# A fused graph layer: seven precomputed tiles in earlier chunks, and another order of VectorE's work

### What does this kernel compute?

```python
xn = _layernorm(x)
msgs = silu(concatenate([xn[src], edge_attr_64]) @ W + b)        # 106250 x 256
gnn = norm(segment_sum(msgs, dst, 6250)) * gamma + beta
q, k, v = split(xn @ Wqkv.T)                                     # 8 heads of 64; k, v normed per head
mix = (q @ (k.T @ v) / n) @ Wout.T + bout
x = x + gnn + mix
xf = _layernorm(x)
idx = argmax(xf @ router_w.T + router_b)
x = x + relu(relu(xf @ W1[idx] + b1[idx]) @ W2[idx] + b2[idx])
```

### What does the change do?

Seven of the 33 kept tiles move. Before, 21 stand in chunks 50 to 110 (every third) and 12 in chunks 122 to 170. After, 7 stand in chunks 36 to 48 (every second), 21 in chunks 50 to 110, and 5 in chunks 122, 128, 134, 140 and 146. The number of kept tiles and of gathers stays.

On VectorE, `c_pages` and `c_ranks` of a batch go from step 12 to step 13 and to the head of the chunk's work, `c_rows_bias` from step -1 to step 2, `c_moments` of the second norm from step 4 to step 5, and the addition of the windows (ADD_BLOCK) from 6 to 7 chunks after. The numbers are chunks after the batch's first one; a batch starts every 6 chunks. ScalarE's roots stay at steps 2 and 5. A small PSUM region goes from bank 6 to bank 7.

The rare part, which these inputs never enter, is written anew: one flag `rare_i` that all engines read after the main block, and inside it the old second flag, in place of two flags that are read one after the other. The experts' loop for the rare case is a short one of its own (`rerun_*`).

```diff
-KEPT_FIRST = 50
+KEPT_FIRST = 36
-KEPT_ALONE = 21
-KEPT_CHUNKS = [KEPT_FIRST + QUADS * i for i in range(KEPT_ALONE)]
-KEPT_CHUNKS += sorted([122 + 6 * b for b in range(9)] + [124 + 6 * b for b in (0, 3, 6)])
+KEPT_ALONE = 28
+KEPT_CHUNKS = [36 + 2 * i for i in range(7)] + [50 + QUADS * i for i in range(21)]
+KEPT_CHUNKS += [122 + 6 * b for b in range(5)]
...
-        after_region = banks[0:EXPERTS, 6, P:P + 2]
+        after_region = banks[0:EXPERTS, 7, P + 2:P + 4]
...
-            PLACE, COPY_WINDOW, ADD_BLOCK = 5, 4, 6
+            PLACE, COPY_WINDOW, ADD_BLOCK = 5, 4, 7
...
+                        b = batch_at(n, 13)
+                        if b is not None:
+                            c_pages(dve, b)
+                            c_ranks(dve, b, b)
                         s = supertile_at(n, -1)
                         if s is not None and s >= 1:
                             make_mask(s)
...
-                        b = batch_at(n, 12)
-                        if b is not None:
-                            c_pages(dve, b)
                         b = batch_at(n, 18)
                         if b is not None:
                             c_slots(dve, b, b)
-                        b = batch_at(n, 12)
-                        if b is not None:
-                            c_ranks(dve, b, b)
                         b = batch_at(n, 6)
                         if b is not None:
                             c_norm(dve, b, b)
-                        b = batch_at(n, -1)
-                        if b is not None:
-                            c_rows_bias(dve, b)
...
                         b = batch_at(n, 2)
                         if b is not None:
                             c_centre(dve, b, b)
+                            c_rows_bias(dve, b)
...
-                        b = batch_at(n, 4)
-                        if b is not None:
-                            c_moments(dve, b, b, 1)
                         b = batch_at(n, 16)
                         if b is not None:
                             c_offsets(dve, b)
+                        b = batch_at(n, 5)
+                        if b is not None:
+                            c_moments(dve, b, b, 1)
...
-            more = nc.values_load(more_i[0:1, 0:1], min_val=0, max_val=1)
-            with nc.If(more):
...
-            any_missed = nc.values_load(miss_i[0:1, 0:1], min_val=0, max_val=1)
-            with nc.If(any_missed):
...
+            rare = nc.values_load(rare_i[0:1, 0:1], min_val=0, max_val=1)
+            with nc.If(rare):
+                any_missed = nc.values_load(miss_i[0:1, 0:1], min_val=0, max_val=1)
+                with nc.If(any_missed):
```

More of the change, by code:

```diff
@@ L896, in program @@
             KEPT_INVERT = tuple(at + 1 for at in KEPT_ROOT)
-            assert KEPT_AVERAGE[0] < KEPT_ROOT[0] < KEPT_STATS[1] and KEPT_AVERAGE[1] < KEPT_ROOT[1] < KEPT_FIRST - 5
+            assert KEPT_AVERAGE[0] < KEPT_ROOT[0] < KEPT_STATS[1] and KEPT_INVERT[0] < KEPT_FIRST - 5 and KEPT_AVERAGE[1] < KEPT_ROOT[1] < KEPT_CHUNKS[KEPT_EARLY] - 6
             assert all((at - KV_AT) % 2 == 1 for at in KEPT_ROOT)
@@ L1137, in run_vector, with rerun_sync, rerun_pool @@
                     add_result(end - 1, q)
+            PAIRS_DONE = MAIN * HALF
+            ALL_PAIRS = ITERS * HALF
+            def rerun_sync(sp):
+                with sp.Fori(0, ALL_PAIRS) as u:
+                    sp.wait_ge(result_made, u + PAIRS_DONE)
+                    sp.dma_start(slot_rows[:, 0:2, :], slot_tiles[:, bass.ds(u * 2, 2), :]).then_inc(rows_landed[0], 16)
+            def rerun_pool(pool):
+                with pool.Fori(0, ALL_PAIRS) as u:
+                    pool.wait_ge(result_made, u + PAIRS_DONE + 1)
+                    pool.sem_inc(tick, 1)
+                    for a in range(2):
+                        pool.indirect_dma_start(out, bass.IndirectOffsetOnAxis(ap=node[:, a:a + 1], axis=0), result[:, a, :], None,
+                                                bounds_check=NT * P - 1, oob_is_err=False).then_inc(result_stored[0], 16)
+                pool.wait_ge(result_stored[0], 64 * MAIN + 32 * ALL_PAIRS)
@@ new lines, in rerun_tensor @@
+            def rerun_tensor(pe):
+                with pe.Fori(0, ALL_PAIRS) as u:
+                    pe.wait_ge(slots_normed, u + PAIRS_DONE + 1)
+                    pe.wait_ge(slots_t_made, u + PAIRS_DONE)
+                    for a in range(2):
+                        for k in range(KC):
+                            cols = slice(k * P, (k + 1) * P)
+                            ins = pe.transpose(banks[:, 0, a * D + k * P:a * D + (k + 1) * P], slot_xf[:, 0, a, cols], ident[:, :])
+                    ins.then_inc(slots_turned, 1)
+                    pe.wait_ge(slots_t_made, u + PAIRS_DONE + 1)
+                    pe.wait_ge(weights_picked, u + PAIRS_DONE + 1)
+                    pe.wait_ge(hidden_t_made, u + PAIRS_DONE)
+                    for k in range(KC):
+                        for a in range(2):
+                            ins = pe.matmul(banks[a * HID:(a + 1) * HID, 2, 0:P], weights[:, 0, a, k * HID:(k + 1) * HID],
+                                            slot_xt[:, 0, a, k * P:(k + 1) * P], start=(k == 0), stop=(k == KC - 1))
+                    ins.then_inc(hidden_summed, 1)
+                    pe.wait_ge(result_made, u + PAIRS_DONE)
+                    pe.wait_ge(chosen_spread, u + PAIRS_DONE + 1)
+                    for a in range(2):
+                        rows = slice(a * HID, (a + 1) * HID)
+                        pe.matmul(banks[:, 4 + a, 0:D], chosen_rows[rows, 0, :], b2_split[rows, :], start=True, stop=False)
+                    pe.wait_ge(hidden_t_made, u + PAIRS_DONE + 1)
+                    for a in range(2):
+                        rows = slice(a * HID, (a + 1) * HID)
+                        ins = pe.matmul(banks[:, 4 + a, 0:D], hidden_t[rows, 0, :], weights[rows, 0, a, KC * HID:PICK], start=False, stop=True)
+                    ins.then_inc(result_summed, 1)
@@ new lines, in rerun_scalar @@
+            def rerun_scalar(act):
+                with act.Fori(0, ALL_PAIRS) as u:
+                    act.wait_ge(result_summed, u + PAIRS_DONE)
+                    for a in range(2):
+                        expert = act.value_load(tile_expert[0:1, bass.ds(u * 2 + a, 1)], min_val=0, max_val=EXPERTS - 1)
+                        ins = act.copy(weights[:, 0, a, :], packs[:, bass.ds(expert, 1), :])
+                    ins.then_inc(weights_picked, 1)
+                    act.wait_ge(slots_turned, u + PAIRS_DONE + 1)
+                    act.wait_ge(hidden_summed, u + PAIRS_DONE)
+                    act.copy(slot_xt[:, 0, :, :], banks[:, 0, :].rearrange("p (a d) -> p a d", a=2)).then_inc(slots_t_made, 1)
+                    act.wait_ge(hidden_summed, u + PAIRS_DONE + 1)
+                    act.activation(hidden_t[:, 0, :], banks[:, 2, 0:P], ACT.Relu,
+                                   bias=b1_pairs[:, bass.ds(u, 1)]).then_inc(hidden_t_made, 1)
@@ new lines, in rerun_vector @@
+            def rerun_vector(dve):
+                with dve.Fori(0, ALL_PAIRS) as u:
+                    dve.wait_ge(rows_landed[0], (u + MAIN + 1) * 16)
+                    dve.wait_ge(slots_turned, u + PAIRS_DONE)
+                    for a in range(2):
+                        ins = dve.tensor_scalar(slot_xf[:, 0, a, :], slot_rows[:, a, 0:D], slot_rows[:, a, MEAN:MEAN + 1],
+                                                slot_rows[:, a, RSTD:RSTD + 1], ALU.subtract, ALU.mult)
+                    ins.then_inc(slots_normed, 1)
+                    dve.wait_ge(result_summed, u + PAIRS_DONE)
+                    dve.tensor_scalar(chosen_rows[:, 0, :], ones[:, :], chosen_pairs[:, bass.ds(u, 1)], None,
+                                      ALU.mult).then_inc(chosen_spread, 1)
+                    dve.wait_ge(result_summed, u + PAIRS_DONE + 1)
+                    dve.wait_ge(result_stored[0], u * 32 + 64 * MAIN)
+                    dve.tensor_copy(node[:, 0:2], slot_rows[:, 0:2, NODE])
+                    dve.scalar_tensor_tensor(out=result[:, 0:2, :], in0=banks[:, 4:6, 0:D], scalar=0.0, in1=slot_rows[:, 0:2, 0:D],
+                                             op0=ALU.max, op1=ALU.add).then_inc(result_made, 1)
@@ new lines, in program, with each_tile, _, load @@
+            rare = nc.values_load(rare_i[0:1, 0:1], min_val=0, max_val=1)
+            with nc.If(rare):
+                any_missed = nc.values_load(miss_i[0:1, 0:1], min_val=0, max_val=1)
+                with nc.If(any_missed):
+                    with nc.Block() as block:
+                        def each_tile(engine, body):
+                            with engine.Fori(0, NS) as s:
+                                with engine.Fori(0, TILES // 2) as pair:
+                                    for half in range(2):
+                                        body(s, pair, half, (s * (TILES // 2) + pair) * 2 + half)
+                        @block.sync
```

(120 more changed lines are left out.)

140 lines of the change are left out of this document (10 added, 130 removed).

### What does the profiler show before the change?

The page is one execution under the profiler, slowest core; times in us unless marked ns, Lnnn a source line. Parts: engine busy times, 40 slices in busy tenths (PEclk is TensorE's granted clock), DMA queues, the critical chain, the costliest instruction groups (busy, mean ns, idle before and its releaser), DMA issues.

```text
span 1250.6 us, 20792 instructions
## 1 busy us (share of the span) xinstructions
PE 1062.4 (85%) x6821; PEld 628.8 (50%) x6821; DVE 852.6 (68%) x2140; ACT 716.1 (57%) x998; POOL 916.7 (73%) x962
## 2 busy tenths in 40 slices
PE   7998999988999999996677897787898887863882
PEld 6874444444545545453344555455555554543551
DVE  5786777765666566565576777777788878884762
ACT  2245888877888878893244444444444444411872
POOL 7777777777777777777777777777777777752675
PEclk8997999999999999998888778888777778765997
DMA  9996666665555665555655555555555555468561
GB/s 297 371 328 189 174 176 196 175 169 164 166 165 170 181 175 171 162 144 175 160 144 156 162 146 153 156 152 156 155 151 154 152 154 159 156 167 211 182 193 39
DMA packets 145258, 219.04 MB, mean 175 GB/s; under 512 B 23333, under 2 KB 114733, under 8 KB 145152
## 3 DMA queue, kind: packets, MB, share of 16 engines
q0 software_dynamic: 45376, 122.14, 33.0%
q1 hardware_dynamic: 99776, 95.58, 27.6%
HBM read 181.19 MB, written 38.41 MB: 176 GB/s over the span
## 4 chain that ended last, share of the span: by engine, by line
PE 31%; POOL 30%; DVE 19%; issue 14%; DMA 4%; DVEq 0%; SPq 0%; POOLq 0%; ACT 0%; ACTq 0%
POOL msg L1321 28%; PE banks L1392 8%; PE banks L1497 4%; DVE msg L1637 4%; PE banks L1420 4%; PE banks L1429 4%; PE banks L1443 3%; POOL out L985 1%; DVE c_stats L515 1%; DMA out<-msg,node 1%; PE banks L1398 1%; DMA msg<-y_dram,src_i 1%; DVE node_work L581 1%; DVE node_work L563 1%; PE banks L1486 1%
## 5 line engine op out<-in xcount | busy, mean ns | idle before, releaser
L1321 POOL DMA_INDIRECT msg<-y_dram,src_i x778 | 750.2, 964 | 238.3 <-issue 234.0
L1637 DVE TENSOR_TENSOR msg<-msg,banks 128x1024 f32<-128x1024 f32 x210 | 255.9, 1219 | 223.3 <-DMA msg<-y_dram,src_i 114.1
L1984 ACT ACTIVATE msg<-msg 128x1024 f32<-128x1024 f32 x210 | 222.0, 1057 | 286.3 <-DVE msg L1637 283.3
L1392 PE MATMUL banks<-w_edge,attr_sb 64*128 64x256 f32 x1680 | 276.2, 453 | 118.0 <-DVE msg L1637 117.7
L1392 PEld LDWEIGHTS banks<-w_edge,attr_sb 64*128 64x128 f32 x1680 | 166.2, 210 | 210.0 <-issue 97.3
L1443 PE MATMUL banks<-node_rows 128*128 128x512 f32 x392 | 191.3, 610 | 0.0
L1420 PE MATMUL banks<-msg,mask 128*32 128x256 f32 x1680 | 152.9, 440 | 0.0
L1443 PEld LDWEIGHTS banks<-node_rows 128*128 128x128 f32 x392 | 69.7, 191 | 75.6 <-issue 71.6
L1984 ACT ACT_TABLE_LOAD x79 | 101.4, 1283 | 1.4
L1429 PE MATMUL banks<-window,place_mask 128*128 128x256 f32 x280 | 89.0, 447 | 0.0
L985 POOL DMA_INDIRECT out<-msg,node x64 | 63.7, 996 | 32.2 <-issue 16.5
(11 more groups left out here) (240 smaller groups left out, 1494.0 us busy)
## 6 DMA issues: line engine op xcount, KB each, us to landing
attr_sb<-in_attr SPq DMA_DIRECT2D x140, 192.0 KB
msg<-y_dram,src_i POOLq DMA_INDIRECT x778
sorted_in<-empty_row SPq DMA_DIRECT2D x16, 650.0 KB
msg<-sorted_in SPq DMA_DIRECT2D x16, 520.0 KB, 4.1
node_rows<-xt_dram SPq DMA_DIRECT2D x49, 128.0 KB, 4.3
y_dram<-msg SPq DMA_DIRECT2D x12, 512.0 KB, 6.8
xt_dram<-acc SPq DMA_DIRECT2D x12, 512.0 KB, 8.8
node_work<-xt_dram SPq DMA_DIRECT2D x15, 384.0 KB, 3.7
```

The costliest lines, as they stand in the source:

```text
L1321: pool.indirect_dma_start(msg[:, c, g, :], None, y_dram, bass.IndirectOffsetOnAxis(ap=src_i[:, n * GROUPS + g:n * GROUPS + g + 1], axis=0) ...
L1392: ins = pe.matmul(banks[:, a, g * D:(g + 1) * D], attr_sb[rows, s % 2, k, g, :], w_edge[rows, :], start=True, stop=not last_kept)
L1637: dve.tensor_tensor(m, m, banks[:, 0:2, :], ALU.add).then_inc(msg_added, 1)
L1984: act.activation(msg[:, c, :, :], msg[:, c, :, :], ACT.Silu).then_inc(silu_done, 1)
```

### How fast was the old version?

| what | value |
| --- | --- |
| time, median of 3 runs (lowest to highest) | 1253.29 us (1251.39 to 1254.02) |
| the profiled execution's own time | 1252.52 us |
| its span in the trace | 1250.6 us |
| TensorE matmul busy | 1062.4 us, 85% |
| VectorE busy | 852.6 us, 68% |
| ScalarE busy | 716.1 us, 57% |
| GpSimd busy | 916.7 us, 73% |
| chain that ended last, by engine | TensorE 31%, GpSimd 30%, VectorE 19%, issue 14%, DMA 4% |

### Faster or slower?

Run time went down by 1.0%.

The kernel after the change takes 1239.86 us (median of 4 runs, 1239.74 to 1240.06), the kernel before 1252.49 us (4 runs on the same chip, 1251.39 to 1254.02). The ratio is 0.9899, with an interval of 0.9881 to 0.9916: 12.6 us faster. The profiled execution took 1240.06 us and has a span of 1236.0 us.

The account below looks back on a forecast made before the run. It took GpSimd's gathers to bind the middle, TensorE and VectorE the late part. Terms 8.9 + 5.6 + 2 + 1 = 17.5 us off 1253.3 gave 1235.8, predicted as 1236 us, between 1227 and 1248.

Parts of the forecast that it names:

- Gathers bind the middle, so seven fewer there give 8.9 us by chunk 120: Chunks 36 to 48, where GpSimd's gathers bind: seven gathers fewer bring the consumer to chunk 120 about 8.9 us earlier.
- Seven kept tiles out of the late part give 5.6 us: Late part, where the consumer binds: seven kept tiles go, at 0.8 us each, 5.6 us in all.
- The new order of VectorE's work gives 2 us, by spreading one crowded chunk of each period: VectorE's work in each period: the new order spreads the one crowded chunk, given 2 us.
- The terms add up: Whole run: 8.9 + 5.6 + 2 + 1 = 17.5 us, taken from 1253.3 us.
- The gather total stays, so some 20 us are open: End of the gathers: 35 us of slack caps the gain; 49 scatters must still follow 1060 us, leaving some 20 us.
- One flag instead of two gives 1 us: End of the program: one flag read instead of two gives about 1 us.
- The slower rival: ScalarE's second root now stalls each period by 1.6 us: ScalarE: root and two table loads before the next activation, 1.6 us in 15 periods, 24 us, near 1260; slower: chance 0.07.

### Why was the prediction right, and where its steps missed?

The forecast was 1236 us, and 1239.86 us was measured. The main cause of the gain: before, the engines that use the gathered tiles (the consumer) fell behind the gathers in the late part, from 2.0 us at chunk 131 to 23.3 us at chunk 206. After, they are 2.6 us behind at chunk 206. That takes away 20.7 us; the gathers themselves come 10.7 us later, so chunk 206 is reached 10.0 us earlier. Another 2.9 us come from the end of the program. Either half of the change removes the lag by itself: with only the seven kept tiles moved it was 5.3 us at chunk 206, with only VectorE's new order 3.2 us.

- *Gathers bind the middle, so seven fewer there give 8.9 us by chunk 120.* Right in kind, too large: the addition of chunk 119 starts 5.0 us earlier in the whole change and 5.8 us earlier with the move alone, and between 2.2 and 5.8 us earlier in the six traces that have the moved tiles. The lag at chunk 119 is about 2 us before and after, so the rest did not go into waits. It went into the gathers: up to chunk 119 they were stretched by 3.9 us more in sum than before, while GpSimd's pauses between them stayed at 0.30 us. Why they were stretched there, ahead of the node batches, is open.
- *Seven kept tiles out of the late part give 5.6 us.* Right in kind, too small. With only the kept tiles moved, the stretch from chunk 119 to 209 took 456.1 us instead of 464.2, 8.1 us less. That kernel took 1241.38 us against 1255.75, 14.4 us less, where this term and the one above had promised 14.5; the agreement is luck, as one was too large and the other too small by about 3 us each.
- *The new order of VectorE's work gives 2 us, by spreading one crowded chunk of each period.* Mis-sized, and the reason holds only in part. The new order alone took 1245.78 us against 1255.75, 10.0 us less; where kept tiles stand, six chunks took 29.4 us instead of 32.0. The crowded stretch did shrink. But where neither gathers nor kept tiles hold the consumer, with nine late gathers left out under either order, six chunks took 30.75 us in both, though TensorE's granted clock, as a share of the full one, was 0.73 under the old order and 0.84 under the new one. Why the order helps beside kept tiles, by the spreading or by the clock, is not shown.
- *The terms add up.* This step failed. Each part alone takes away the same lag, and what lies under it is the chain of gathers. On one chip the move gave 14.4 us, the order 10.0 us, and both together, with the old end of the program, 8.8 us. So it is luck that the sum of 17.5 us came near the measured 12.6: with the order's own 10.0 us in place of 2, the same sum would have been 25.5 us.
- *The gather total stays, so some 20 us are open.* The reserve was read rightly in the kernel before: GpSimd waited 23.2 us for slot numbers in front of the 49 scatters, and 0.6 us after. That the gathers' total stays failed. Their number stayed, but their busy time grew from 750.2 to 760.7 us, and the last one started at 1070.4 instead of 1060.0 us, so the last scatter started only 10.6 us earlier (1135.5 instead of 1146.1). In the new order the bias addition stands right behind the centring, both with two operands in SBUF, and a gather that meets them takes up to 2.02 us instead of 0.95. Gathers that meet one of the two cost 6.0 us more than before, of the 10.5. With the bias addition moved away from the centring, gathers over 1.6 us fell from 10 to 1 and the last gather started 3.8 us earlier, but the kernel took 1242.35 us, a ratio of 0.9896 against 0.9899: no gain. In the kernel before, a gather that began 0.20 us into a 0.96 us bias addition took 1.58 us. VectorE was not held in turn: a bias addition that began 0.24 us into a gather took 0.96 us, no longer than the others.
- *One flag instead of two gives 1 us.* Right in kind: 9.5 us from the last store's issue to the end became 6.6 us, and was 9.5 us again with the old flags and the old rare part in the changed kernel. Flags and code size were not told apart, so no run shows what a flag read alone takes.
- *The slower rival: ScalarE's second root now stalls each period by 1.6 us.* In the trace before, a table load took 1.28 us and a root 0.30 us, 1.6 us together. The stall did not come: ScalarE's idle time before the activations of the messages fell from 286.3 to 281.5 us.

What stays open is whether the new order is worth anything on top of the move. The move alone had a ratio of 0.9893 (0.9867 to 0.992), the whole change 0.9899 (0.9881 to 0.9916) with an end that is 2.9 us shorter; the intervals overlap. With both, gathers and consumer bind nearly alike: nine late gathers left out of the whole change brought the last addition forward by 4.8 us for 14.5 us of gathers, while the same cut in the move alone brought it forward by nothing. What sets the consumer's 30.75 us for six chunks without a kept tile, in both orders, was not taken apart.

### What carries over to other kernels?

Two changes that shorten the same lag don't add: before summing terms, look at how far the consumer stands behind its producer (here 23 us), and at where the producer alone would end. Here GpSimd's waits for slot numbers, 23.2 us before and 0.6 us after, show that the reserve was used up. A producer that seems never to wait is no fixed cost; its instructions can be stretched by what another engine does at the same time (here a single gather from 0.95 to 2.02 us, and all of them from 750.2 to 760.7 us), so compare its busy time after the change and not only its count. Where a step is moved on VectorE, look at which operations become neighbours, above all such with two SBUF operands beside gathers that GpSimd issues: here the gathers over 1.05 us that overlap the centring or the bias addition cost 5.5 to 8.2 us above their usual time in the four traces with the two apart, and 8.3 to 12.2 us in the four with the two back to back.

### What did the runs show of the hardware?

The gathers' median length is 946 to 949 ns in the eight traces; the 32 to 53 of a trace that took over 1.1 us hold 66 to 84% of the time above 0.945 us. How long one is stretched depends on the moment at which it begins. In the eight traces 66 gathers began while a bias addition ran and had over 0.15 us left to run: every one of them ended 0.82 us after the end of the addition. A gather that had begun up to 0.9 us before a bias addition was not stretched where the addition stood away from the centring (0 of 44 above 1.1 us). Where it stood right behind the centring, all 18 of them were. An example is the gather of 2.01 us that began 0.24 us before the bias addition: the centring still ran for its first 0.3 us, and it ended 0.82 us after the bias addition, as if it had begun during it. So a gather whose first part is held by one such instruction meets the next one as well. VectorE's side was not held: the bias addition right behind the centring took 0.94 to 0.95 us, with or without a gather already running. Back to back, the two cost 11.5 us over the loop of the whole change (gathers over 1.05 us that overlap either, time above 0.945 us), and 8.3 to 12.2 us in the four traces of that order; apart, 5.5 us in the kernel before and up to 8.2 us in the other three.

TensorE's granted clock (as a share of the full one), as the mean of an execution, was 0.87 to 0.89 in every run with the old order of VectorE's work and 0.89 to 0.91 in every one with the new order. From 900 to 1020 us it was 0.72 before and 0.84 after. The time did not follow it: with the nine late gathers left out, six chunks took 30.75 us at 0.73 and at 0.84.
